# Probabilities of eight more batches turned by DMA, the selection's sums in a bank of their own, and one POOL block three steps later

## The chip, the cores and the metric

The kernel runs on one core of a Trainium2 chip. The metric is the device time of one execution in microseconds (us); less is better. The engines of the core run side by side, each with its own instruction queue in program order: TensorE (PE, matmuls; its weight loads are PEld), VectorE (DVE), ScalarE (ACT), GpSimd (POOL) and SyncE (SP, which here only issues DMAs). They wait for each other through semaphores.

## What is computed

A gated cross attention layer and a mixture of experts layer behind it, over 64 batches of 128 tokens of 256 features:

```python
x = x + tanh(g_xattn) * attention(layernorm(x), ctx, ctx)     # 16 heads of 16, rotary q and k
h = layernorm(x)
logits = silu(h @ router_w1) @ router_w2
probs = softmax(logits.T)                                      # one row per expert
w, idx = top_k(probs, 64); w = w / (w.sum() + 1e-9)            # 64 tokens per expert and batch
gate  = silu(h[idx] @ w1[e]);  value = h[idx] @ w2[e]          # 16 experts, 256 -> 512
out   = scatter_add(idx, ((gate * value) @ w3[e]) * w)         # 512 -> 256
x = x + tanh(g_ffn) * out
```

In this kernel a batch is one of the 64 sequences of `x`, each expert takes its best 64 tokens of it, and eight batches together form a group for the experts.

## The kernel before

Every float32 operand is split into a high and a low float16 half, and every product is made of three float16 matmuls (`three_pass`, L45). So each result that PE makes is copied out twice, by ACT (the high half, `high`, L1122) and by DVE or POOL (the low half).

**Two stages.** The first loop (batches up to 15) does attention alone and ends about 226 us into the span. Then come 128 units, `u` = 0 to 127; a unit is one expert on one group of eight batches (512 tokens). Units do the experts' matmuls, and the attention of batches 16 to 63 is woven between them: two units make a **round** `t` = 16 + u // 2, and a round has eight **steps** `s` = 0 to 7 (four hidden slices `f` of each of two units). Round t scores and weighs batch t, and works on the projections and the routing of its neighbours. From round 64 on only experts are left.

**The order on each engine is written out by hand** in four loops with the same `u`, `f`, `s`. Of a step, PE does `up_gate` (six matmuls of 512 columns into bank G), scores in odd steps, `up_value` (six into bank V), some attention work, `down` of the unit before (twelve of 256 columns into bank Y) and a `gather` for later. DVE does `weighted` (Y to SBUF, L1553), `gate` (L1568), `gated` (L1575) and its share of attention. ACT does `u_high`, `tokens`, `gate_tanh` (L1256) and its share. POOL does `u_low` (L688), `add_rows` (L699, a scattering DMA), and then one piece: `split_h` in step 0, `a_high` and `a_low` in step 1, the three parts of the rotation in steps 2, 3 and 4, `rstd` in step 6, `qk_low` in step 7. SP issues the other DMAs in an order of its own.

**The probabilities.** The exponentials `Pr` of a batch (four blocks c = 0 to 3 of four heads) have to be transposed before `weigh_v` can multiply them with V. Up to batch 23 PE does it (`turn_p`, L819: four float32 transposes into bank 1), then ACT and DVE split the bank into the halves of `PT` (DVE at L1385). From batch 24 on (`DMA_FROM`, `by_dma`) ACT and DVE split `Pr` in SBUF into `PS` (DVE at L1380) and a DMA transpose issued by SP turns both halves at once. `PS` lies in the buffer `w1_raw` (so the trace calls it `w_raw`), which is free only once the 16 experts' weights have been read.

**Weights.** In units 0 to 15 (rounds 16 to 23) each expert's three matrices are read raw (512 KB each), split by ACT (L1122, 128x1024) and DVE (L1361, 128x1024), written to DRAM as halves and used; later units read the halves back.

**The selection.** Once a unit, `select` (L993) sums up slots and gates for the expert's tokens with four small matmuls. Its result `sel` lies in the upper half of bank Y, beside the output of `down`; so it waits until `weighted` has emptied that bank, and the next `down` waits until DVE has read `sel` (`slots_of`, L1561).

**The gates.** Once a group (eight rounds), `split_weights` on POOL (L580 to L593, six instructions) splits the gates of the next group's tokens into three bfloat16 parts. It stands in step 1 of rounds 22, 30, 38, 46, 54, 62 and 70.

Three waits that the prediction follows: `bias_qk` on DVE in step 4 (L1468) waits for `rotate_sin` on POOL in step 3 (L626), since it overwrites its input; `project_v` on PE in step 6 waits for `route_act` on ACT (L1139), which reads the bank M that both use; `project_qk` on PE in step 3 waits for `add_att` on DVE (L1439), for the same bank.

## Time and profile before

| | us |
|---|---|
| median of 3 runs (2666.47 to 2668.77) | 2668.23 |
| the profiled execution's own time | 2667.05 |
| span of its trace | 2665.2 |
| PE busy | 2572.2 (97%) |
| PE weight loads | 1708.7 (64%) |
| POOL busy | 2081.5 (78%) |
| DVE busy | 1925.6 (72%) |
| ACT busy | 1569.2 (59%) |
| granted TensorE clock, mean | 0.989 |

The span goes from the first to the last instruction; the time of the execution is some 2 us longer. A matmul row of the trace has its whole latency as its length, while the next one starts before it ends: what a matmul costs PE is the distance of two starts, not its length. An idle time in square brackets at the end of a row is what the engine waited just before it, and for whom.

### The profile page before, as it was taken

To read this page: it belongs to the slowest core of one execution; us is meant where nothing else is said; L and a number is where in the kernel's file an instruction comes from. 1 tells how busy PE (TensorE), PEld (TensorE's weight loads), DVE (VectorE), ACT (ScalarE), POOL (GpSimd) and SP (SyncE) were. 2 spreads that over 40 slices of the span, in tenths; PEclk is the share of its full clock that TensorE was granted. 3 is DMA by queue.
4 is the path that set the end of the run, shared out by engine and by line. 5 is a ranking of instruction groups with operands and counts; after the bars stand their busy time and mean duration, and the time that the engine had idled before them with its cause. 6 is when DMAs were issued, how large, how long until landed. Compare 5 with 4: busy or idle time off the path is not lost. (4 is left out here: it accounts for less than half of the span.)

```text
span 2665.2 us, 61102 instructions
## 1 busy us (share of the span) xinstructions
PE 2572.2 (97%) x20640; PEld 1708.7 (64%) x20640; DVE 1925.6 (72%) x3665; ACT 1569.2 (59%) x3646; POOL 2081.5 (78%) x1994
## 2 busy tenths in 40 slices
PE   6888999999999999999999999999999999999997
PEld 4775666666666666666666666666666666666664
DVE  5887889777886877777787787878777655555543
ACT  5887676665665666566656656656665544444442
POOL 5776887878888888888888888888878776666666
PEclk8999999999999999999999999999999999999999
DMA  5876888879989989988987998899898755555554
GB/s 138 164 151 162 207 223 201 210 155 182 194 169 185 183 175 196 174 185 181 197 178 165 200 180 183 181 180 193 171 194 168 166 133 127 126 128 127 127 129 89
DMA packets 665651, 451.63 MB, mean 169 GB/s; under 512 B 499456, under 2 KB 608000, under 8 KB 665344
## 3 DMA queue, kind: packets, MB, share of 16 engines
q1 hardware_dynamic: 591616, 380.59, 56.8%
q0 software_dynamic: 73728, 67.14, 21.9%
q8 instruction: 169, 2.77, 0.4%
q14 instruction: 138, 1.13, 0.1%
HBM read 228.43 MB, written 100.66 MB: 123 GB/s over the span
## 5 line engine op out<-in xcount | busy, mean ns | idle before, releaser
L45 PE MATMUL bank<-X,W 128*128 128x512 f16 x6144 | 1458.4, 380 | 2.0 <-ACT X L1122 1.5
L699 POOL DMA_INDIRECT out_dram<-Y,slot_row x512 | 820.9, 1603 | 199.9 <-DVE Y L1553 115.9
L45 PEld LDWEIGHTS bank<-X,W 128*128 128x128 f16 x6144 | 582.8, 98 | 545.4 <-issue 2.2
L688 POOL TENSOR_TENSOR U<-sg,U 128x512 f16<-128x512 f32 x512 | 654.5, 1278 | 292.0 <-ACT U L1122 291.1
L45 PE MATMUL bank<-W,U 128*128 128x256 f16 x6144 | 757.5, 273 | 2.4 <-DVE Y L1553 1.7
L45 PEld LDWEIGHTS bank<-W,U 128*128 128x128 f16 x6144 | 590.4, 98 | 106.1 <-DVE Y L1553 2.6
L1122 ACT ACTIVATE U<-sg 128x512 f16<-128x512 f32 x512 | 323.9, 633 | 532.1 <-DVE sg L1575 529.2
L1568 DVE SCALAR_TENSOR_TENSOR sg<-sg,bank 128x512 f32<-128x512 f32 x512 | 350.9, 685 | 367.4 <-ACT sg L1256 364.2
L1256 ACT ACTIVATE sg<-bank 128x512 f32<-128x512 f32 x512 | 305.5, 597 | 296.7 <-PE bank L45 278.6
L1122 ACT ACTIVATE X<-bank 128x512 f16<-128x512 f32 (+1 forms) x513 | 302.0, 594 | 173.4 <-PE bank L952 161.8
L1575 DVE SCALAR_TENSOR_TENSOR sg<-bank,sg 128x512 f32<-128x512 f32 x512 | 349.9, 683 | 19.7 <-DVE sg L1568 0.9
L1553 DVE TENSOR_SCALAR Y<-bank,slots 128x256 f32<-128x256 f32 x512 | 245.1, 479 | 161.3 <-PE bank L45 159.2
L1150 ACT ACTIVATE Pr<-bank,mn 128x128 f32<-128x128 f32 x1024 | 291.3, 376 | 4.6 <-DVE mn L1374 4.5
L952 PE MATMUL bank<-pick,H 128*128 128x256 f16 x1024 | 195.0, 273 | 2.8 <-DVE pick L1542 1.4
L1542 DVE TENSOR_TENSOR pick<-POS,iota 128x512 f16<-128x512 f16 x128 | 179.4, 1404 | 0.0
L1374 DVE TENSOR_REDUCE mn<-bank 128x4 f32<-128x512 f32 x256 | 174.2, 680 | 1.1 <-PE bank L808 1.0
L45 PE MATMUL bank<-WT,xT 128*128 128x256 f16 x1152 | 155.3, 283 | 13.0 <-DVE xT L1418 6.4
L1380 DVE TENSOR_TENSOR w_raw<-Pr,w_raw 128x512 f16<-128x512 f32 x160 | 164.3, 1027 | 0.0
L45 PEld LDWEIGHTS bank<-V,PT 128*128 128x128 f16 x3072 | 111.9, 96 | 69.5 <-DVE PT L1385 26.5
L45 PEld LDWEIGHTS bank<-WT,xT 128*128 128x128 f16 x1152 | 109.9, 100 | 41.0 <-ACT r_z L1139 11.9
L45 PE MATMUL bank<-V,PT 128*128 128x17 f16 x3072 | 116.4, 172 | 19.1 <-DVE PT L1385 18.6
L626 POOL TENSOR_TENSOR rot_b<-qk,rope 128x256 f32<-128x256 f32 x128 | 115.4, 1120 | 0.0
(129 smaller groups left out, 2634.5 us busy)
## 6 DMA issues: line engine op xcount, KB each, us to landing
W<-w_split SPq DMA_DIRECT2D x336, 512.0 KB, 6.1
w_raw<-in_w_dram SPq DMA_DIRECT2D x48, 512.0 KB, 5.0
w_split<-W SPq DMA_DIRECT2D x48, 512.0 KB, 3.5
x_in<-in_x_dram SPq DMA_DIRECT2D x64, 128.0 KB, 4.0
c_in<-in_ctx_dram SPq DMA_DIRECT2D x64, 128.0 KB
x_res<-in_x_dram SPq DMA_DIRECT2D x64, 128.0 KB
out_dram<-x SPq DMA_DIRECT2D x64, 128.0 KB
out_dram<-Y,slot_row POOLq DMA_INDIRECT x512
```

Of the source, the lines that this page charges most:

```text
L45: mm = eng.matmul(out, stationary(a, k), moving(b, k), start=(first and n == 0), stop=(last and n == len(todo) - 1), skip_group_check=True)
L688: pool.tensor_tensor(U[:, u % 2, LO, f, :], sg[:, f % 2, :], U[:, u % 2, HI, f, :], ALU.subtract).then_inc(s_u_lo, 1)
L699: pool.indirect_dma_start(out=out_rows, out_offset=bass.IndirectOffsetOnAxis(ap=slot_row[:, u % 2, t:t + 1], axis=0), in_=Y[:, t, :], in_o ...
L952: mm = pe.matmul(dst[:, 256 * k:256 * (k + 1)], H[:, n % RING, half, k * P:(k + 1) * P], pick[:, q % 2, b // 2, :, b % 2, :], start=True, ...
L1122: return act.activation(out, in_, ACT.Copy, scale=scale)
L1150: a = act.activation(Pr[:, c % 2, h, :], S_bank(n, c)[:, h * P:(h + 1) * P], ACT.Exp, bias=mn[:, c % 2, h:h + 1], scale=-1.0)
L1256: act.activation(sg[:, f % 2, :], G_ps[:, :], ACT.Tanh, scale=0.5 / W_UP).then_inc(s_th_done, 1)
L1374: dve.tensor_reduce(mn[:, c % 2, :], S_bank(n, c)[:, :].rearrange("p (h k) -> p h k", h=4), AX_X, ALU.min).then_inc(s_min_done, 1)
L1542: dve.tensor_tensor(pick[:, q % 2, b2, :, :, :], pos.rearrange("p b i -> p i b").unsqueeze(3).broadcast_to([P, QE, 2, TOP]), iota[:, :].un ...
L1553: dve.tensor_scalar(Y[:, t, :], Y_ps[:, 0:D], slots[:, u % 2, t, 0:1], None, ALU.mult).then_inc(s_y_sb, 1)
L1568: dve.scalar_tensor_tensor(out=sg[:, f % 2, :], in0=sg[:, f % 2, :], scalar=1.0, in1=G_ps[:, :], op0=ALU.add, op1=ALU.mult).then_inc(s_gat ...
L1575: dve.scalar_tensor_tensor(out=sg[:, f % 2, :], in0=V_ps[:, :], scalar=0.5 / (W_UP * W_UP), in1=sg[:, f % 2, :], op0=ALU.mult, op1=ALU.mul ...
```

## The change

- `DMA_FROM` goes from START + 8 (batch 24) to START (batch 16): the eight batches 16 to 23 are turned by DMA too. The places of `p_high`, `p_low`, `weigh_v`, `divide`, `att_out`, `att_high` and `att_low` of these batches go with it, since all of them ask `by_dma`. On SP 32 transposes are added between the weight DMAs.
- `PS` gets a buffer of its own, since `w1_raw` is in use until round 23. The room comes from the ring of normalised tokens `H` (`RING` from 24 to 20 batches; `split_h` waits for the gather of the batch 20 before).
- `sel` moves to bank 1, which no transpose of probabilities uses any longer once batch 15 is done. `select` no longer waits for `weighted`, and `down` no longer for `slots_of`.
- `split_weights` on POOL moves from step 1 to step 5.
- `add_att` on DVE moves ahead of `weighted` in step 3.

```diff
--- before.py
+++ after.py
@@ -24,7 +24,7 @@
 
 ATT_UP = 16.0
 SEL = 6
-RING = 24
+RING = 20
 START = 16
 FIRST = -5
 HI, LO = 0, 1
@@ -167,8 +167,7 @@
         W3 = sb("W3", [P, 2, 2, FC, D], F16)
         parts = [W1, W2, W3]
         split = [nc.dram_tensor(f"w{i + 1}_split", [E, P, 2, D * F // P], F16).ap() for i in range(3)]
-        PS = raw[0][:, :, :].rearrange("p k f -> p (k f)").bitcast(F16).rearrange(
-            "p (b a h q) -> p b a h q", b=2, a=2, h=4)
+        PS = sb("PS", [P, 2, 2, 4, P], F16)
         XS = raw[1][:, :, :].rearrange("p k f -> p (k f)").bitcast(F16).rearrange(
             "p (b a k q) -> p b a k q", b=2, a=2, k=2 * K)
         pick = sb("pick", [P, 2, TILES, QE, 2, TOP], F16)
@@ -188,7 +187,7 @@
         G_ps, V_ps, Y_ps, X_ps = banks[4:8]
         first_banks = [X_ps, Y_ps, V_ps, G_ps]
         att_ps = small[:, 0:HEADS * (HD + 1)].rearrange("p (h d) -> p h d", d=HD + 1)
-        sel = Y_ps[:, D:D + TILES * 2 * SEL].rearrange("p (t b c) -> p t b c", t=TILES, b=2)
+        sel = banks[1][:, 0:TILES * 2 * SEL].rearrange("p (t b c) -> p t b c", t=TILES, b=2)
 
         def S_bank(n, c):
             return banks[0] if n >= START or c % 2 == 0 else banks[4]
@@ -196,7 +195,7 @@
         def PT_bank(n, c):
             return banks[1] if n >= START or c % 2 == 0 or (n, c) == (START - 1, 3) else banks[5]
 
-        DMA_FROM = START + E // 2
+        DMA_FROM = START
 
         def by_dma(n):
 
@@ -596,7 +595,7 @@
                 if has(n):
                     pool.wait_ge(s_h_sb, n + 1)
                     if n >= RING:
-                        pool.wait_ge(s_x_ps, 16 * (4 * (n // GB - 3) + 3) + 2 * (n % GB) + 2)
+                        pool.wait_ge(s_x_ps, 16 * (4 * ((n - RING) // GB) + 3) + 2 * ((n - RING) % GB) + 2)
                     pool.tensor_copy(H[:, n % RING, HI, :], h32[:, :]).then_inc(s_h_hi, 1)
                     pool.wait_ge(s_h_hi, n + 1)
                     pool.tensor_tensor(H[:, n % RING, LO, :], h32[:, :], H[:, n % RING, HI, :],
@@ -722,9 +721,6 @@
                     if s == 0:
                         split_h(t - 3)
                     if s == 1:
-                        g, k = routed(t - 2)
-                        if k == 0:
-                            split_weights(g)
                         a_high(t - 4)
                         a_low(t - 4)
                     if s == 2:
@@ -733,8 +729,12 @@
                         rotate_sin(t + 2)
                     if s == 4:
                         rotate_sum(t + 2)
-                    if s == 5 and not by_dma(t - 1):
-                        att_low(t - 1)
+                    if s == 5:
+                        if not by_dma(t - 1):
+                            att_low(t - 1)
+                        g, k = routed(t - 2)
+                        if k == 0:
+                            split_weights(g)
                     if s == 6:
                         rstd(t)
                         if by_dma(t - 1):
@@ -972,7 +972,6 @@
             def down(u, t):
                 if t == 0:
                     split_ready(pe, 2, u)
-                    pe.wait_ge(s_sel_sb, u + 1)
                 need(pe, s_y_sb, 4 * u + t)
                 for k in range(FC):
                     if t == 0:
@@ -987,7 +986,8 @@
                 if u % E == 0:
                     pe.wait_ge(s_aux_rows, u // E + 1)
                     pe.wait_ge(s_aux_col, 3 * (u // E + 1))
-                need(pe, s_y_sb, 4 * u)
+                if u == 0:
+                    pe.wait_ge(s_p_lo, 4 * START)
                 need(pe, s_sel_sb, u)
                 for t in range(TILES):
                     mm = pe.matmul(sel[:, t, :, :], pick[:, u // QE % 2, t, u % QE, :, :],
@@ -1153,8 +1153,6 @@
 
             def p_high(n, c):
                 if has(n) and by_dma(n):
-                    if turned(n, c) == 0:
-                        act.wait_ge(w_lo[0], E)
                     need(act, s_pT_in, 16 * (turned(n, c) - 1))
                     act.wait_ge(s_exp_done, 4 * n + c + 1)
                     high(PS[:, c % 2, HI, :, :], Pr[:, c % 2, :, :]).then_inc(s_ps_hi, 1)
@@ -1657,6 +1655,8 @@
                 for f in range(FC):
                     s = 4 * (u % 2) + f
                     g, k = routed(t)
+                    if s == 3:
+                        add_att(t - 2)
                     if s == 4:
                         bias_qk(t + 3)
                     if previous(u, f)[0] >= 1:
@@ -1677,8 +1677,6 @@
                         if by_dma(t):
                             p_low(t, 0)
                         x_moments(t + 5)
-                    if s == 3:
-                        add_att(t - 2)
                     if s == (4 if by_dma(t - 1) else 3):
                         divide(t - 1)
                         att_out(t - 1)
```

**PE, round 19, from `project_qk` in step 3** (`WT,xT` x12) over `select` in step 4 (`AUX,pick`) to the end of step 4. Before:

```order
L45 MATMUL bank<-WT,xT 128x256 x12
L45 MATMUL bank<-W,U 128x256 x12
L952 MATMUL bank<-pick,H 128x256 x2
L45 MATMUL bank<-X,W 128x512 x6
L993 MATMUL bank<-AUX,pick 128x12 x4
L45 MATMUL bank<-X,W 128x512 x6
L45 MATMUL bank<-V,PT 128x17 x12
L45 MATMUL bank<-rw,aT 128x16 x3
L45 MATMUL bank<-W,U 128x256 x12
L819 MATMUL bank<-ident,Pr 128x128 x4
```

Now, from one row earlier:

```order
L45 MATMUL bank<-V,PT 128x17 x12
L45 MATMUL bank<-WT,xT 128x256 x12
L45 MATMUL bank<-W,U 128x256 x12
L952 MATMUL bank<-pick,H 128x256 x2
L45 MATMUL bank<-X,W 128x512 x6
L993 MATMUL bank<-AUX,pick 128x12 x4
L45 MATMUL bank<-X,W 128x512 x6
L45 MATMUL bank<-rw,aT 128x16 x3
L45 MATMUL bank<-W,U 128x256 x12
L952 MATMUL bank<-pick,H 128x256 x2
```

`weigh_v` (`V,PT`) stands in step 3 and no longer in step 4, and the four transposes at the end of step 4 are gone (as are those of steps 0, 2 and 6).

**DVE, round 19, from the split of the weights in step 2** (`W<-w_raw,W`) on. Before:

```order
L1361 SCALAR_TENSOR_TENSOR W<-w_raw,W 128x1024
L1553 TENSOR_SCALAR Y<-bank,slots 128x256
L1439 SCALAR_TENSOR_TENSOR x<-bank,x_scale,x_res 128x256
L1424 RECIPROCAL den<-bank 128x16
L1430 SCALAR_TENSOR_TENSOR att<-bank,den 128x256
L1568 SCALAR_TENSOR_TENSOR sg<-sg,bank 128x512
L1374 TENSOR_REDUCE mn<-bank 128x4
L1575 SCALAR_TENSOR_TENSOR sg<-bank,sg 128x512
L1468 SCALAR_TENSOR_TENSOR qk<-bank,bqk 128x512
L1553 TENSOR_SCALAR Y<-bank,slots 128x256
L1385 TENSOR_TENSOR PT<-bank,PT 128x512
L1561 TENSOR_REDUCE slots<-bank 64x8 x2
```

Now:

```order
L1359 SCALAR_TENSOR_TENSOR W<-w_raw,W 128x1024
L1437 SCALAR_TENSOR_TENSOR x<-bank,x_scale,x_res 128x256
L1551 TENSOR_SCALAR Y<-bank,slots 128x256
L1566 SCALAR_TENSOR_TENSOR sg<-sg,bank 128x512
L1372 TENSOR_REDUCE mn<-bank 128x4
L1573 SCALAR_TENSOR_TENSOR sg<-bank,sg 128x512
L1466 SCALAR_TENSOR_TENSOR qk<-bank,bqk 128x512
L1551 TENSOR_SCALAR Y<-bank,slots 128x256
L1378 TENSOR_TENSOR PS<-Pr,PS 128x512
L1559 TENSOR_REDUCE slots<-bank 64x8 x2
L1422 RECIPROCAL den<-bank 128x16
L1428 SCALAR_TENSOR_TENSOR att<-bank,den 128x256
```

`x` (`add_att`) has changed places with `Y` (`weighted`); `den` and `att` (`divide`, `att_out`) stand in step 4 behind the two `slots`, ahead of the next `gate`; and the low half of the probabilities is made from `Pr` in SBUF, not from the bank.

**POOL, round 30.** Before, from `u_low` of step 1 to the end of step 2's `add_rows` (the first two `AUX` rows begin `split_weights`):

```order
L688 TENSOR_TENSOR U<-sg,U 128x512
L699 DMA out_dram<-Y,slot_row 8192x256
L580 CAST AUX<-rows_in 128x128x3
L583 CAST AUX<-WT 128x128
L586 TENSOR_TENSOR w_left<-WT,AUX 128x128
L588 CAST AUX<-w_left 128x128
L591 TENSOR_TENSOR w_left<-w_left,AUX 128x128
L593 CAST AUX<-w_left 128x128
L641 TENSOR_TENSOR aT<-r_a,zeros 128x128
L646 TENSOR_TENSOR aT<-r_a,aT 128x128
L688 TENSOR_TENSOR U<-sg,U 128x512
L699 DMA out_dram<-Y,slot_row 8192x256
```

Now, from step 4's `u_low` to step 6's:

```order
L687 TENSOR_TENSOR U<-sg,U 128x512
L698 DMA out_dram<-Y,slot_row 8192x256
L634 TENSOR_TENSOR rot_a<-rot_a,rot_b 128x512
L687 TENSOR_TENSOR U<-sg,U 128x512
L698 DMA out_dram<-Y,slot_row 8192x256
L579 CAST AUX<-rows_in 128x128x3
L582 CAST AUX<-WT 128x128
L585 TENSOR_TENSOR w_left<-WT,AUX 128x128
L587 CAST AUX<-w_left 128x128
L590 TENSOR_TENSOR w_left<-w_left,AUX 128x128
L592 CAST AUX<-w_left 128x128
L687 TENSOR_TENSOR U<-sg,U 128x512
```

The six instructions of `split_weights` stand behind `rot_b` (step 3) and the sum of the rotation (step 4), and ahead of step 6's `u_low` (`U<-sg,U`), its `add_rows` and `rstd`.

## Rows read from the trace of the kernel before

**Rows 1.** The page: busy time, share of the span and instructions.

```profile
PE 2572.2 (97%) x20640; PEld 1708.7 (64%) x20640; DVE 1925.6 (72%) x3665; ACT 1569.2 (59%) x3646; POOL 2081.5 (78%) x1994
```

**Rows 2.** Windows of a round, of the stretch after a long wait: length, busy, clock, DMA.

```profile
286.50:328.60 42.10, 41.11 (x334) 27.63 (x334) 35.90 (x58) 28.84 (x62) 33.94 (x30) 1.00 0.86 213
584.50:622.90 38.40, 38.40 (x316) 25.46 (x316) 27.20 (x51) 23.86 (x56) 31.89 (x31) 1.00 1.00 186
...
818.50:822.80 4.30, 4.30 (x25) 2.56 (x22) 2.82 (x8) 1.86 (x6) 3.54 (x3) 0.60 0.83 56
```

**Rows 3.** PE's waits, 244 to 584 us (rounds 16 to 23): total, times, longest.

```profile
PE bank L993 <- DVE Y L1553: 3.7, 6, 2.4
PE bank L45 <- ACT r_z L1139: 2.5, 7, 0.4
PE bank L45 <- DVE x L1439: 2.4, 5, 0.9
```

**Rows 4.** The same view from 584 to 2640 us.

```profile
PE bank L993 <- DVE Y L1553: 9.1, 10, 1.9
```

**Rows 5.** The same view of the whole span.

```profile
PE bank L45 <- DVE slots L1561: 0.5, 1, 0.5
```

**Rows 6.** PE's timeline in round 19: start, length, [idle before].

```profile
366.17 1.47 PE L45 MATMUL bank<-WT,xT 128*128 128x256 f16 x12 [0.35 <-DVE x L1439]
...
373.80 0.60 PE L819 MATMUL bank<-ident,Pr 128*128 128x128 f32 x4
374.23 0.38 PE L952 MATMUL bank<-pick,H 128*128 128x256 f16 x2
...
379.13 2.75 PE L45 MATMUL bank<-X,W 128*128 128x512 f16 x12
...
382.55 0.83 PE L45 MATMUL bank<-WT,xT 128*128 128x256 f16 x6 [0.38 <-ACT r_z L1139]
```

**Rows 7.** DVE's timeline in the same round, steps 3 and 4.

```profile
365.56 0.47 DVE L1439 SCALAR_TENSOR_TENSOR x<-bank,x_scale,x_res 128x256 f32<-128x256 f32 x1
...
369.56 0.69 DVE L1468 SCALAR_TENSOR_TENSOR qk<-bank,bqk 128x512 f32<-128x512 f32 x1 [1.13 <-POOL rot_b L626]
...
371.55 0.69 DVE L1568 SCALAR_TENSOR_TENSOR sg<-sg,bank 128x512 f32<-128x512 f32 x1
```

**Rows 8.** ACT's timeline in the same round, step 6.

```profile
382.22 0.28 ACT L1139 ACTIVATE r_z<-bank 128x128 f32<-128x128 f32 x1
```

**Rows 9.** Groups: `p_low` by either way: busy us, mean ns | idle before.

```profile
L1380 DVE TENSOR_TENSOR w_raw<-Pr,w_raw 128x512 f16<-128x512 f32 x160 | 164.3, 1027 | 0.0
...
L1385 DVE TENSOR_TENSOR PT<-bank,PT 128x512 f16<-128x512 f32 x96 | 64.9, 676 | 7.7 <-ACT PT L1122 6.1
```

**Rows 10.** POOL's timeline in round 30, step 1.

```profile
801.93 1.56 POOL L699 DMA_INDIRECT out_dram<-Y,slot_row  x1 [0.15 <-issue]
802.96 1.17 POOL L580 CAST AUX<-rows_in 128x384 bf16<-128x384 f32 x1
...
807.26 0.46 POOL L641 TENSOR_TENSOR aT<-r_a,zeros 128x128 f16<-128x128 f32 x1
```

**Rows 11.** PE's timeline in round 30, step 4.

```profile
818.30 0.26 PE L993 MATMUL bank<-AUX,pick 128*128 128x12 bf16 x4 [1.89 <-DVE Y L1553]
...
820.25 2.65 PE L45 MATMUL bank<-W,U 128*128 128x256 f16 x12
```

**Rows 12.** POOL's timeline in round 26, steps 5 to 7.

```profile
666.26 1.56 POOL L699 DMA_INDIRECT out_dram<-Y,slot_row  x1 [0.15 <-issue]
669.43 1.15 POOL L688 TENSOR_TENSOR U<-sg,U 128x512 f16<-128x512 f32 x1 [1.61 <-ACT U L1122]
...
679.82 1.36 POOL L688 TENSOR_TENSOR U<-sg,U 128x512 f16<-128x512 f32 x1 [0.22 <-ACT U L1122]
```

**Rows 13.** PE's timeline behind it, `down` in step 0 of round 27.

```profile
681.37 1.47 PE L45 MATMUL bank<-W,U 128*128 128x256 f16 x12
```

**Rows 14.** DMA issues by line: times, size, median us to landing.

```profile
w_raw<-in_w_dram SPq DMA_DIRECT2D x48, 512.0 KB, 5.0
```

## The prediction

> **What bounds the kernel now.** I read the page first: PE is busy for 97% of the span [rows 1], and no other engine comes near. So an edit is worth what it takes from PE's queue or from PE's waits, and a wait on another engine matters only where PE ends up waiting for it. Then I cut the woven part into rounds. A round of the batches that PE transposes takes 42.1 us, one of the batches that the DMA transposes 38.4 us, in which PE has no idle time at all (busy 38.40 of 38.40) [rows 2]. Of the difference of 3.7 us only part is the transposes, so I asked who PE waits for: in rounds 16 to 23 mainly for Y ahead of `select`, for ACT's `r_z` ahead of `project_v`, for DVE's `x` ahead of `project_qk` [rows 3]; later almost only for Y ahead of `select` [rows 4]. Last I read the engines' timelines around each of these waits.
>
> **Term 1, the transposes.** Four of them start at 373.80 and the next matmul at 374.23: 0.43 us for four [rows 6], though their row says 0.60. 32 such fours go: 32 x 0.43 = 13.8 us of PE's queue. The Trainium skill (TensorE: Matmul & The Clock Gate, Part 4: PE-mode transpose) gives a transpose about 275 ns inside a kernel. By that figure 128 transposes would be 35 us; it is the latency of one, which the rows confirm, and the distance of the starts decides.
>
> Does the gain stay? In a round 1.7 us leave PE's queue (4 x 0.43). With the 0.4 us that `select` waits in most of these rounds, a round would fall from 42.1 to 40.0 us if all else kept pace. It doesn't, at three places:
> - `project_v` in step 6. Its wait is set by ACT, which after `gate_tanh` first splits a weight matrix and only then reads bank M: `r_z` starts at 382.22 and PE goes on at 382.55, 3.42 us after step 6's `up_gate` began at 379.13 [rows 6, 8]. That distance stays. Before, the 0.3 us of `weigh_v` filled part of it; now `weigh_v` stands in step 7, on top. So 0.3 us come back.
> - `project_qk` in step 3 goes when DVE's `x` is out (365.56 + 0.47, PE at 366.17) [rows 6, 7]. `add_att` now stands one instruction earlier, which gives 0.4 us. But `p_low` in step 2 now reads two SBUF operands while POOL works: 1027 ns in the mean against 676 ns out of the bank [rows 9]. Net, DVE is there 0.1 to 0.4 us earlier, and PE would be 0.43 earlier: 0.2 us come back.
> - `up_gate` of step 5 needs step 4's `gate`. Now it starts at 371.55, some 2.2 us ahead of PE [rows 6, 7]. `weighted` of step 3 is 0.4 us later (behind `add_att`), so POOL's `add_rows`, its `rot_b` and the `bias_qk` that waits 1.13 us for it are 0.4 us later too [rows 7]; `divide` and `att_out` (0.65 us) now stand ahead of this `gate`; the split of `Pr` adds some tenths. PE comes 1.1 us earlier. So the 2.2 us of slack are used up, and I take 0.5 us of a new wait.
>
> A round thus falls to 40.0 + 0.3 + 0.2 + 0.5 = 41.0 us, 1.1 us less. For eight rounds, with 0.3 more in round 23, which splits no weights: **-9.1 us**. The bounds: nothing comes back (2.1 a round, -17), or DVE has no room at all (it is busy 35.90 of 42.10 already [rows 2], and four `p_low` at the worst add 1.4 us or more; -4).
>
> The added waits on SP: `turn_probabilities(t, 0)`, `(t, 1)` and `(t, 2)` now stand among the stores and loads of weights, each of which waits for DVE's split. Tightest is block 2: SP issues it only behind the split, store and load of step 6, and PE wants it in step 1 of the next round, some 11 us after the issue. A load of 512 KB lands 5.0 us after its issue [rows 14], and a transpose behind it a little later, so I cost the wait at nothing. The cover is 5 us. The DMA engines take it: their share is 0.86 here, and 1.00 in a round in which PE never waits [rows 2].
>
> **Term 2, `select` in the later rounds.** PE waits 9.1 us in 10 places for Y [rows 4]; the start of the next matmul shows about 0.16 us more each, as the pipeline runs empty: 10.7 us. Four are long, 1.9 us of idle time each (8.3 us with the drain), and are term 3. The six short ones go, and with some too short for the view I take **-2.7 us**. Nothing takes their place: `down` comes a whole `up_value` (1.3 us) behind `select` and asks for a Y that is older.
>
> **Term 3, the gates' split.** In round 30 `split_weights` keeps POOL from 802.96 to 807.26, 4.3 us [rows 10]. The pieces behind it are late, `rot_b` too; `bias_qk` on DVE waits for that, `weighted` stands behind `bias_qk`, and PE waits 1.89 us ahead of `select` [rows 11]. Then the granted clock falls: 0.60 in the 4.3 us from 818.5 on (the 1.2 GHz level for most of them), and `down` takes 2.65 us instead of 1.47 [rows 2, 11, 13]. That is about 1.6 us more; two of the four long waits of rounds 30 to 54 have it, and the one of 2.4 us in round 22 [rows 3].
>
> In step 5 the block comes after the whole rotation, so this chain is gone. What is late next: POOL is free from about 667.3 (1.03 us after `add_rows` starts [rows 10, 12]) to 669.43, 2.1 us, and has 0.22 us ahead of the `u_low` at 679.82 [rows 12]. So that `u_low` ends 4.3 - 2.1 - 0.2 = 2.0 us later. `down` in step 0 wants it for its last quarter, from 681.37 + 9 x 0.109 = 682.35 on, and it ends at 681.18 now [rows 12, 13]: 1.2 us of slack. PE waits 0.8 us there, 0.95 with the drain. At that length no wait of this trace was followed by a lower clock. Rounds 30, 38, 46, 54: 8.3 + 2 x 1.6 - 4 x 0.95 = **-7.7 us**. Round 22: 2.4 + 0.2 + 1.5 for the clock, less 0.5 (there the slack is larger): **-3.6 us**. Rounds 62 and 70 have no attention behind `rot_b` and stay. The bounds: no new wait (-15.6), or a wait as long as now, clock included (0).
>
> The Trainium skill (SBUF — State Buffer, SBUF: two separate sides) says that a DVE instruction with two SBUF inputs and a POOL instruction that reads SBUF lock each other out for a whole instruction. The 1027 ns against 676 ns [rows 9] agree. Taken to the end, it makes POOL's block in step 5 hold up DVE's `p_low` of step 6, and each `p_low` of rounds 16 to 23; the second is rival B.
>
> **Term 4, the end.** The last `down` no longer waits for `slots_of` (0.5 us [rows 5], with the drain and `select` itself 0.7): **-0.7 us**. The smaller ring costs nothing: the gather of the batch 20 before is three rounds old.
>
> **The sum**: -9.1 - 2.7 - 7.7 - 3.6 - 0.7 = -23.8 us. Against the profiled execution of 2667.05 us that is 2643.2; the median of the runs is 1.2 us higher, so **2644 us**.
>
> **Rivals.**
> - A, all of it is gained: DVE and ACT keep pace, rounds 16 to 23 give 2.1 us each (-17) and the POOL block costs no new wait (-15.6). For it: POOL and DVE start earlier wherever they wait for PE. Against it: ACT's distance of 3.42 us. -17 - 15.6 - 2.7 - 0.7 = -36, or a little less: 2632 to 2638. Chance 0.2.
> - B, DVE becomes the bound of rounds 16 to 23: each `p_low` meets POOL and DVE's idle time, 6.2 us a round [rows 2], is too split up to be used. Then these rounds give 0.5 us each (-4), the sum is -19, and with waits at `gate` that repeat in rounds 20 and 21, where routing is added, -15: 2649 to 2653. Chance 0.17.
> - C, the POOL block only moves its wait: `u_low` is late by more than 3 us (POOL instructions stretch beside DVE's), PE waits 2 us in step 0 of five rounds and the clock falls. Terms of the split give 0: 2655. Chance 0.08. It decides from where the wait comes near the 1.89 us of [rows 11].
> - D, slower than before: the transposes of block 2 land over 11 us after their issue, behind a store and a load each, since the 32 added ones lift the DMA share from 0.86 to about 1.0. PE then waits over 2 us in step 1 of eight rounds, and each such wait lowers the clock for another 1.6 us. To end above 2673 it takes 30 us, 3.7 a round. Chance 0.04. Against it: the share of 1.00 without a wait [rows 2].
> - E, the change doesn't do what it says, or gains and losses cancel: within 0.2%. The order shows the 32 fours gone, so little is left: 0.05.
>
> **How the numbers follow.** My own forecast has 0.46 (2639 to 2649). A measurement of this kernel can tell about 0.2% (5.3 us) from no change. Faster by more than that, below 2662.9: the forecast, A, B, C, 0.91. Same: E and the edge of C, 0.05. Slower: D, 0.04. The range from 2634 to 2655 us holds the forecast, half of A, B and half of C, and with that about 8 in 10.
>
> **What would show it.** In the new trace: no L819 row but one after 226 us; a round at 41 us (38 to 40 for A, 41.5 for B); no wait of `select`; PE's waits ahead of `project_v` at 0.6 to 0.7 us idle in steps 6, and a new one ahead of `up_gate` in steps 5 for DVE's `gate`; in step 0 of rounds 23, 31, 39, 47 and 55 a wait of `down` for POOL's `u_low` of 0.5 to 1 us, and a clock of 1.00 in those stretches; no wait of PE for `PT`. I would be wrong if DVE's slack in step 4 is not used up (A) or if DVE's `p_low` grows to 1.5 us everywhere (B).

## The result, and the profile after

The changed kernel takes 2660.6 us in the median (2655.7 to 2662.69 in six executions; a seventh, of 6740 us, stands apart from all others and is left out of the range and the ratio), against 2668.77 us for the kernel before beside it. The ratio is 0.9963, with a 95% interval from 0.9952 to 0.9973: some 10 us faster, where I had forecast 24, and outside my range (2634 to 2655 us). The profiled execution took 2655.7 us, its span is 2653.9 us.

PE is still the engine that is nearly full, and it has lost the 128 transposes; the busy line of the page, to be held against [rows 1]:

```profile
PE 2550.3 (96%) x20512; PEld 1688.5 (64%) x20512; DVE 1920.8 (72%) x3665; ACT 1566.4 (59%) x3646; POOL 2089.5 (79%) x1994
```

PE is busy 21.9 us less, but the span fell by 11.3 us only: half of what left PE's queue came back as idle time. The windows of a round tell where (the columns are those of [rows 2]; the first two rows answer to its first two, the third goes from the first `select`, in step 4 of round 16, to that in step 4 of round 24, the fourth on to that of round 60, and they are called rounds 16 to 23 and rounds 24 to 59 from here on; the fifth is the 4.3 us behind the wait for `u_low` in step 0 of round 31):

```profile
327.70:369.30 41.60, 39.27 (x319) 25.85 (x318) 34.99 (x57) 28.66 (x61) 34.62 (x31) 1.00 0.99 240
618.00:656.40 38.40, 38.40 (x316) 25.50 (x315) 29.70 (x51) 23.68 (x56) 31.70 (x30) 1.00 0.89 186
...
245.40:579.60 334.20, 315.06 (x2548) 207.43 (x2547) 287.29 (x489) 226.77 (x489) 280.10 (x246) 1.00 1.01 229
579.60:1976.10 1396.50, 1389.15 (x11318) 916.99 (x11317) 1077.93 (x2024) 851.67 (x2034) 1170.60 (x1103) 1.00 0.90 184
...
833.70:838.00 4.30, 4.24 (x39) 2.72 (x40) 2.98 (x7) 2.23 (x4) 3.98 (x5) 1.00 1.18 142
```

The same two stretches of the kernel before, which were not shown yet:

```profile
244.40:584.50 340.10, 330.19 (x2673) 221.66 (x2672) 282.54 (x491) 227.46 (x488) 276.20 (x246) 0.99 0.82 200
584.50:1986.70 1402.20, 1391.18 (x11319) 918.43 (x11319) 1088.69 (x2022) 854.18 (x2034) 1166.29 (x1103) 1.00 0.90 183
```

In rounds 16 to 23 PE's busy time falls by 15.1 us, but its idle time grows from 9.9 to 19.1 us. So these rounds give 5.9 us; rounds 24 to 59 give 5.7, all that is behind them 0.7, and what lies ahead of the first `select` is 1.0 us longer in this pair of traces. (Most of that is the first loop, whose code is the same: in the fourteen traces of this study the first `up_gate` of the woven part starts between 223.7 and 228.5 us, the first `select` between 242.3 and 247.5. So below I compare what comes from the first `select` on, called the woven part, and the medians beside it.)

Who PE waits for, 245 to 580 us (to be held against [rows 3]):

```profile
PE bank L45 <- ACT r_z L1139: 7.5, 7, 1.5
PE bank L45 <- DVE x L1437: 6.2, 6, 1.6
PE bank L45 <- POOL U L687: 2.1, 1, 2.1
PE bank L45 <- DVE sg L1566: 1.9, 7, 0.4
```

and from 580 to 2640 us (against [rows 4]):

```profile
PE bank L45 <- POOL U L687: 3.0, 4, 1.3
PE bank L45 <- DVE sg L1566: 1.5, 5, 0.5
...
PE bank L45 <- DVE Y L1551: 1.2, 2, 0.6
PE bank L45 <- DVE sg L1573: 0.9, 1, 0.9
```

No `select` stands in either list any more, and no wait for `PT` by DMA. The two waits for Y stand at 2637 and 2639 us, at the very end of the span, and the kernel before has the same ones there, behind 2640. But the two waits that were there already have grown: for `r_z` from 2.5 to 7.5 us, for `x` from 2.4 to 6.2 us. PE's timeline of the same steps of round 19 as in [rows 6]:

```profile
365.20 1.47 PE L45 MATMUL bank<-WT,xT 128*128 128x256 f16 x12 [1.11 <-DVE x L1437]
...
372.74 1.47 PE L45 MATMUL bank<-X,W 128*128 128x512 f16 x6 [0.25 <-DVE sg L1566]
...
377.74 2.75 PE L45 MATMUL bank<-X,W 128*128 128x512 f16 x12
381.45 0.83 PE L45 MATMUL bank<-WT,xT 128*128 128x256 f16 x6 [0.96 <-ACT r_z L1139]
```

`project_qk` waits 1.11 us instead of 0.35; `up_gate` of step 5 waits 0.25; `project_v` comes 3.71 us behind `up_gate` instead of 3.42. And this is DVE just ahead of that `x`, in steps 2 and 3 of round 19:

```profile
358.86 0.69 DVE L1573 SCALAR_TENSOR_TENSOR sg<-bank,sg 128x512 f32<-128x512 f32 x1
359.46 4.06 DVE L1540 TENSOR_TENSOR pick<-POS,iota 128x512 f16<-128x512 f16 x1
...
364.58 0.47 DVE L1437 SCALAR_TENSOR_TENSOR x<-bank,x_scale,x_res 128x256 f32<-128x256 f32 x1
```

with POOL beside it:

```profile
360.02 1.83 POOL L618 TENSOR_TENSOR rot_a<-qk,rope 128x512 f32<-128x512 f32 x1
361.25 1.71 POOL L687 TENSOR_TENSOR U<-sg,U 128x512 f16<-128x512 f32 x1
```

The `pick` operation, which makes the next selection matrices, takes 4.06 us where it takes 0.68 in other steps. It ends 0.56 us behind the end of POOL's pair (361.25 + 1.71 = 362.96), about its own length, as if it did nothing while the two POOL operations ran. In other rounds `pick` comes out in time, and the split of the weights behind it is held instead, here in round 18:

```profile
318.10 0.68 DVE L1540 TENSOR_TENSOR pick<-POS,iota 128x512 f16<-128x512 f16 x1
318.69 4.31 DVE L1359 SCALAR_TENSOR_TENSOR W<-w_raw,W 128x1024 f16<-128x1024 f32 x1
```

So in step 2 of all of rounds 17 to 23 one DVE operation of 4.05 to 4.38 us stands between the gated product and `x`. But the kernel before has such an operation too, in six of these seven rounds (2.17 to 3.39 us), here in round 19:

```profile
360.14 0.69 DVE L1575 SCALAR_TENSOR_TENSOR sg<-bank,sg 128x512 f32<-128x512 f32 x1
360.75 3.36 DVE L1542 TENSOR_TENSOR pick<-POS,iota 128x512 f16<-128x512 f16 x1
```

Was it this that ate the gain, when it was there all along? That is what the experiments had to settle, beside the price of each part.

### The profile page after: what moved, and what is told of

It reads as the page before. It is cut to its first block, busy times and chain, and to the rows that moved or that the text cites. A ratio compares the mean times of both kernels' runs of the same rounds, so it can differ in the third digit from the quotient of the medians.

```text
span 2653.9 us, 60753 instructions
## 1 busy us (share of the span) xinstructions
PE 2550.3 (96%) x20512; PEld 1688.5 (64%) x20512; DVE 1920.8 (72%) x3665; ACT 1566.4 (59%) x3646; POOL 2089.5 (79%) x1994
## 4 chain that ended last, share of the span: by engine, by line
PE 63%; issue 11%; POOL 10%; DVE 7%; ACT 3%; DMA 3%; SPq 2%; DVEq 0%; POOLq 0%; ACTq 0%
PE bank L45 58%; POOL out_dram L698 5%; PE bank L952 3%; DMA out_dram<-Y,slot_row 2%; POOL U L687 1%; PE bank L808 1%; DVE sg L1566 1%; DVE Y L1551 1%; DVE W L1359 1%; DVE PS L1378 1%; ACT sg L1254 1%; POOL rot_b L625 1%; SPq L478 1%; DVE sg L1573 1%; DVE pick L1540 1%
## 5 line engine op out<-in xcount | busy, mean ns | idle before, releaser
L687 POOL TENSOR_TENSOR U<-sg,U 128x512 f16<-128x512 f32 x512 | 673.4, 1315 | 251.5 <-ACT U L1122 251.2
L1540 DVE TENSOR_TENSOR pick<-POS,iota 128x512 f16<-128x512 f16 x128 | 193.9, 1517 | 0.0
L1378 DVE TENSOR_TENSOR PS<-Pr,PS 128x512 f16<-128x512 f32 x192 | 166.7, 868 | 0.0
L1122 ACT ACTIVATE PS<-Pr 128x512 f16<-128x512 f32 x192 | 120.0, 625 | 0.0
```

Of the source, the lines that this page charges most:

```text
L687: pool.tensor_tensor(U[:, u % 2, LO, f, :], sg[:, f % 2, :], U[:, u % 2, HI, f, :], ALU.subtract).then_inc(s_u_lo, 1)
L1122: return act.activation(out, in_, ACT.Copy, scale=scale)
L1378: dve.tensor_tensor(PS[:, c % 2, LO, :, :], Pr[:, c % 2, :, :], PS[:, c % 2, HI, :, :], ALU.subtract).then_inc(s_ps_lo, 1)
L1540: dve.tensor_tensor(pick[:, q % 2, b2, :, :, :], pos.rearrange("p b i -> p i b").unsqueeze(3).broadcast_to([P, QE, 2, TOP]), iota[:, :].un ...
```

## Experiments

Four kernels first, which undo one part of the change or do one alone (beside them the kernel before had 2665.58 us).

**The gates' split back in step 1** (four steps earlier than in the changed kernel, step 5; the title's "three" is a slip).

```diff
 if s == 1:
+    g, k = routed(t - 2)
+    if k == 0:
+        split_weights(g)
     a_high(t - 4)
...
 if s == 5:
     if not by_dma(t - 1):
         att_low(t - 1)
-    g, k = routed(t - 2)
-    if k == 0:
-        split_weights(g)
```

> The changed kernel with the gates' split back in step 1. Theory: the split has to be off the chain rot_b, bias_qk, gate of step 4; with select's bank free the long wait only moves from select to up_gate of step 5 (about 2.5 us in rounds 22, 30, 38, 46, 54, with falls of the clock), so 8 to 12 us slower than the changed kernel: ratio to before 0.999 to 1.002. Rival: the bank of its own was what cured the long wait of select, the place of the split is worth nothing: ratio 0.996 as the changed kernel.

Measured: 2658.47 us, ratio 0.9969 (0.9959 to 0.998). Its woven part is 6.1 us longer than the changed kernel's (2414.6 against 2408.5 us), 5.2 of them in rounds 24 to 59. The medians say less: held against the kernel before beside each, the two differ by 0.0006, some 1.6 us, and the intervals overlap (the trace is that of the slowest of the eight executions here, and of the fastest of six there). That is under the 8 to 12 us of the theory. The late rotation no longer reaches PE through Y and `select`, but through `bias_qk` itself (first line: one wait in each of rounds 30, 38, 46 and 54; round 22 has one of 2.8 us). The second line stands in rounds 36, 44 and 52, which have no split, and these three rounds make up 4.7 of the 5.2 us; after the 2.0 us in round 44 the granted clock fell as well. What ties them to the split isn't shown:

```profile
PE bank L45 <- DVE qk L1466: 4.2, 4, 1.1
PE bank L45 <- DVE sg L1573: 3.4, 3, 2.0
```

**`add_att` back behind `weighted`.**

```diff
-if s == 3:
-    add_att(t - 2)
 if s == 4:
     bias_qk(t + 3)
...
     x_moments(t + 5)
+if s == 3:
+    add_att(t - 2)
 if s == (4 if by_dma(t - 1) else 3):
```

> The changed kernel with add_att back behind weighted in step 3. Theory: the 0.4 us that add_att takes from weighted, add_rows, rot_b, bias_qk and the gate of step 4 make the new wait of 0.41 us ahead of up_gate in step 5; without them that wait goes, and project_qk in step 3 of rounds 16 to 23 waits 0.4 us longer: no change there, 3 to 4 us gained from round 24 on, ratio 0.995. Rival: project_qk is what counts, 3 us lost in rounds 16 to 23 and nothing gained later: ratio 0.9975.

Measured: 2649.91 us, ratio 0.9944 (0.993 to 0.9957), a woven part 4.6 us shorter than the changed kernel's (2403.9 us). This part of the change costs time, and from round 24 on it is what the theory had (3.4 us). With `add_att` first, `weighted` is late by one operation, and with it Y, POOL's `add_rows` and `rot_b`, and then `bias_qk` and the `gate` of step 4. Put back, `gate` is nearly gone from PE's waits in rounds 24 and later, and `x`, one operation later, has come in:

```profile
PE bank L45 <- DVE x L1437: 1.8, 4, 0.5
...
PE bank L45 <- DVE sg L1566: 0.2, 1, 0.2
```

**The selection's sums back in Y's bank**, with the waits of the kernel before.

```diff
-sel = banks[1][:, 0:TILES * 2 * SEL]
+sel = Y_ps[:, D:D + TILES * 2 * SEL]
...
     split_ready(pe, 2, u)
+    pe.wait_ge(s_sel_sb, u + 1)
...
-if u == 0:
-    pe.wait_ge(s_p_lo, 4 * START)
+need(pe, s_y_sb, 4 * u)
```

> The changed kernel with sel back in bank Y and both its waits. Theory: select in step 4 comes about 1.1 us ahead of Y in rounds 16 to 23, and part of that wait takes the place of the 0.41 us ahead of up_gate in step 5: 0.7 us a round, 6 us, and 3 us more from round 24 on: ratio 0.999 to 1.000. Rival: the wait ahead of up_gate in step 5 covers it, so the bank is worth nothing: ratio 0.9965.

Measured: 2667.54 us, ratio 1.0009 (1.0 to 1.0018): all of the gain is gone. The woven part is 13.3 us longer than the changed kernel's (2421.8 us), 3.9 in rounds 16 to 23, 8.6 in rounds 24 to 59 and 0.8 at the end. PE waits for Y at `select` for 7.4 us in rounds 16 to 23, and later:

```profile
PE bank L993 <- DVE Y L1551: 9.8, 14, 1.2
```

With the other parts of the change in place, Y is late more often than before (14 visible waits instead of the 10 of [rows 4]).

**Before, with the split in step 5 and nothing else.**

```diff
 if s == 1:
-    g, k = routed(t - 2)
-    if k == 0:
-        split_weights(g)
     a_high(t - 4)
...
+if s == 5:
+    if not by_dma(t - 1):
+        att_low(t - 1)
+    g, k = routed(t - 2)
+    if k == 0:
+        split_weights(g)
-if s == 5 and not by_dma(t - 1):
-    att_low(t - 1)
```

> The kernel before with only the gates' split moved to step 5. Theory: the five long waits of select and their falls of the clock (15.8 us) go, u_low in step 0 costs about 0.9 us of wait in five rounds: 10 to 11 us less, ratio 0.996. Then the split's place alone is worth all that the whole change gains. Rival: the new wait for u_low costs as much as the old one: ratio 1.000.

Measured: 2659.92 us, ratio 0.9977 (0.9968 to 0.9986). The woven part is 7.9 us shorter than that of the kernel before (2412.9 against 2420.8), 1.7 in rounds 16 to 23 and 6.1 in rounds 24 to 59. So the split's place alone gives as much as two thirds of the whole change (less than the 10 to 11 us of the theory), and the transposes and the bank together gave little on top: something else held rounds 16 to 23.

The next four kernels go after that something in the changed kernel (the kernel before beside them: 2668.09 us).

**`divide` and `att_out` behind the `gate` of their step.**

```diff
-if s == (4 if by_dma(t - 1) else 3):
-    divide(t - 1)
-    att_out(t - 1)
...
+if s == 3 and not by_dma(t - 1):
+    divide(t - 1)
+    att_out(t - 1)
 gate(u, f)
+if s == 4 and by_dma(t - 1):
+    divide(t - 1)
+    att_out(t - 1)
```

> The changed kernel with divide and att_out behind the gate of step 4 instead of ahead of it. Theory: the gate of step 4 comes 0.65 us earlier, so the wait of 0.41 us ahead of up_gate in step 5 goes in every round that has it (3.0 us in rounds 16 to 23, 3.9 us later); in rounds 16 to 23 the wait for ACT's r_z in step 6 takes some of it back: 4 to 6 us less than the changed kernel, ratio to before 0.9945. Rival: the new wait in step 5 is only a place where lateness shows, and moves on to step 6: ratio 0.996.

Measured: 2657.21 us, ratio 0.9955 (0.9941 to 0.9969). The woven part (2409.1 us) is not shorter. PE's wait for `gate` in step 5 is gone, and the same time is lost for the gated product, one operation later on DVE: 5.2 us in 6 places instead of 1.6 in 2. The wait follows DVE's queue, whatever stands in it last.

**ACT's router instruction ahead of the weights' split in step 6.**

```diff
+if s == 6:
+    route_act(t - 3)
 if f in (1, 2) and u + 1 < E:
     weights(f - 1, u + 1)
...
 if s == 6:
-    route_act(t - 3)
     exps(t, 3)
```

> The changed kernel with route_act ahead of the weights' split on ACT in step 6. Theory: the wait of 1.1 us for r_z ahead of project_v, which grew from 0.53 us as weigh_v left step 6, goes in rounds 16 to 22 and nothing else is late by then: 7 us less, ratio 0.9935. Rival: DVE's chain from step 2 to step 5 sets the round, PE only waits longer for x in step 3: ratio 0.996.

Measured: 2657.27 us, ratio 0.9959 (0.9946 to 0.9973); rounds 16 to 23 are 2.8 us shorter (331.4 us). The wait for `r_z` falls from 7.5 to 1.1 us, and some of that turns up again, 0.7 us each at `x` and at POOL's `u_low`. PE's busy time also grows by 1.8 us in this trace, as the granted clock is 0.50 (the 1.2 GHz level) in the 3.4 us behind the wait of 2.8 us for `u_low`:

```profile
PE bank L45 <- DVE x L1438: 6.9, 6, 2.2
PE bank L45 <- POOL U L687: 2.8, 1, 2.8
...
PE bank L45 <- ACT r_z L1139: 1.1, 2, 0.5
```

**`pick` one step later, behind the `gate` of step 3 or 7 and ahead of the gated product.**

```diff
+if f == 3 and i + 1 < QE and q + 1 < NQ:
+    picks(q + 1, i + 1)
 if s == 1:
     minima(t, 1)
...
 gated(u, f)
-if f == 2 and i + 1 < QE and q + 1 < NQ:
-    picks(q + 1, i + 1)
```

> The changed kernel with the pick of every third slice moved behind the gate of the fourth (steps 3 and 7 instead of 2 and 6). Theory: the 4.06 us that the pick takes in step 2 beside POOL's rotation (0.68 us alone) start the chain add_att, weighted, add_rows, rot_b, bias_qk, gate that ends in the wait of step 5; in step 3 POOL is idle, so the pick takes 0.7 us. From round 24 on that chain is 2 us earlier: 4 us less. In rounds 16 to 23 the split of weights behind the pick also reads two SBUF operands and is held up in its place, so nothing or 1 us: ratio 0.9945. Rival: the pick is held up in step 3 as well (rot_b): ratio 0.997 to 0.998.

Measured: **2636.87 us**, ratio 0.988 (0.9865 to 0.9895). DVE's timeline of step 2 of round 19 in this kernel:

```profile
352.16 0.69 DVE L1573 SCALAR_TENSOR_TENSOR sg<-bank,sg 128x512 f32<-128x512 f32 x1
352.77 1.22 DVE L1359 SCALAR_TENSOR_TENSOR W<-w_raw,W 128x1024 f16<-128x1024 f32 x1
353.90 0.48 DVE L1437 SCALAR_TENSOR_TENSOR x<-bank,x_scale,x_res 128x256 f32<-128x256 f32 x1
...
356.25 0.69 DVE L1566 SCALAR_TENSOR_TENSOR sg<-sg,bank 128x512 f32<-128x512 f32 x1 [1.48 <-ACT sg L1254]
```

and POOL's:

```profile
353.53 1.82 POOL L618 TENSOR_TENSOR rot_a<-qk,rope 128x512 f32<-128x512 f32 x1
355.07 1.39 POOL L687 TENSOR_TENSOR U<-sg,U 128x512 f16<-128x512 f32 x1
```

The weights' split now starts 0.76 us ahead of `rot_a`, and takes 1.22 us. `x` follows while `rot_a` runs and takes its usual 0.48 (one of its operands is in PSUM), and DVE then idles 1.48 us. The window of rounds 16 to 23:

```profile
242.30:564.40 322.10, 312.88 (x2549) 207.45 (x2547) 267.43 (x489) 226.99 (x489) 278.71 (x247) 1.00 1.04 238
```

DVE is busy 19.9 us less than in the changed kernel (267.43 against 287.29) with the same operations, and the rounds are 12.1 us shorter. In none of rounds 17 to 23 is an operation of step 2 held any more. Rounds 24 to 59 are 5.4 us shorter. PE no longer waits for `x` at all. The theory had its 4 us from round 24 on about right, and missed rounds 16 to 23: it expected the weights' split to be held in `pick`'s place, and nothing or 1 us there.

**That move together with the three before it** (`add_att` back, `divide` and `att_out` late, the router first). The diff is the sum of theirs.

> All at once on the changed kernel: add_att back behind weighted, divide and att_out behind the gate, route_act ahead of the weights' split, pick in steps 3 and 7. Theory: the four act at different places of the chain; rounds 16 to 23 lose the wait for r_z and step 5's, the later rounds all but the split's: 20 us below before plus the changed kernel's part, 2640, ratio 0.990. Rival: one chain bounds all, and the four together give no more than the best alone: 0.994.

Measured: 2636.87 us, ratio 0.9882 (0.9867 to 0.9897), the same as with `pick` alone. In the traces the woven part is 2.4 us shorter (2388.5 against 2391.0), all of it in rounds 16 to 23 (319.7 us); the medians don't show it. `add_att`'s place cost 4.6 us in the changed kernel; once `pick` is away, the other three together are worth 2.4 us at the most. The hold is back here: in step 2 of rounds 17 to 20 the weights' split takes 4.49 to 4.75 us, and in three of them PE waits 0.92 to 1.06 us for `x`, which stands behind it.

The last four ask whether `pick` held the kernel before as well, and what each part is worth without it (the kernel before beside them: 2666.26 us).

**`pick` moved, in the kernel before.** The edit is that of the kernel of 2636.87 us, so `pick` stands ahead of the gated product here too, not behind it as the lines below have it.

> The kernel before, with the DVE operation that makes the next selection matrices (pick, 128x512) moved from step 2 or 6 to step 3 or 7, behind the gated product. In the trace of before that operation is stretched in step 2 as well, to 3.36 us at the most against 0.68 us alone; in the changed kernel to 4.06 us. Theory 1, the stretched operation cost the changed kernel far more than the kernel before, because there select's wait and the four transposes hid most of it: before falls by 3 to 8 us only, to 2660 to 2665 us, and the change is then worth 23 to 28 us once the operation stands elsewhere. Theory 2, it cost both alike: before falls by about 20 us like the changed kernel did, to 2648 us, and the change is worth about 10 us with or without it, so that my over-estimate has another cause.

Measured: 2664.69 us, ratio 0.9998 (0.9989 to 1.0007): nothing, less still than the 3 to 8 us of theory 1, and 17 us above theory 2. On the same chip the changed kernel with this edit and the router first (it stands below, 2636.7 us) is 28.0 us faster, as theory 1 had it for the difference (23 to 28 us); held against the kernel before beside each, the one with this edit alone is 0.0118 faster, some 31 us. DVE and POOL in step 2 of round 19 show why it gave nothing:

```profile
359.12 0.69 DVE L1575 SCALAR_TENSOR_TENSOR sg<-bank,sg 128x512 f32<-128x512 f32 x1
359.73 3.90 DVE L1361 SCALAR_TENSOR_TENSOR W<-w_raw,W 128x1024 f16<-128x1024 f32 x1
```

```profile
359.60 1.83 POOL L619 TENSOR_TENSOR rot_a<-qk,rope 128x512 f32<-128x512 f32 x1
360.87 1.67 POOL L688 TENSOR_TENSOR U<-sg,U 128x512 f16<-128x512 f32 x1
```

`rot_a` starts 0.48 us after the gated product here, in the changed kernel 1.16 us after it (360.02 and 358.86), with `pick` moved 1.37 (353.53 and 352.16). An operation right behind the gated product starts 0.6 us after it. In the kernel before that is too late whichever operation it is, and the split of the weights takes over the hold (3.90 us; 3.83 to 3.96 in six of rounds 17 to 23). In the changed kernel there is room for one operation ahead of `rot_a`, and `pick` used it up. What waits behind the hold in the kernel before is also shielded by another wait, that of `select`:

```profile
PE bank L993 <- DVE Y L1553: 5.3, 7, 3.1
```

**The split's place, with `pick` moved.** The edit is that of the first experiment.

> The changed kernel with pick in step 3 or 7 (2636.9 us), and the gates' split on POOL put back in step 1. It prices the split's place once the stretched operation is out of the way. Theory 1, my term 3 holds there: rounds 22, 30, 38, 46 and 54 lose about 2 us each and more where the clock falls, +8 to +12 us, 2645 to 2649. Theory 2, without select's wait for Y the late rotation has slack of its own and the place hardly matters: +0 to +4 us, 2637 to 2641. With pick in step 2 it was +6 us in the woven part and +2 in the medians.

Measured: 2645.74 us, ratio 0.9921 (0.9907 to 0.9934): 9.0 us more than 2636.7 (the last kernel below, on the same chip, which has the router first as well) and 8.9 more than 2636.87, as theory 1 had it, 7.5 in the woven part. Rounds 22, 30, 38, 46 and 54 are 1.1 to 1.9 us longer each, and PE waits 3.7 us for `qk` and 2.0 for `gate` from round 24 on, both absent without the edit.

**The bank of the sums, with `pick` moved.** The edit is that of the third experiment.

> The changed kernel with pick in step 3 or 7 (2636.9 us), and the selection's sums put back in Y's bank, with their waits. Theory 1, select's wait for Y is a cost by itself of 13 us or more, as with pick in step 2: 2649 to 2652 us, and my term 2 plus select's part of term 1 and 4 (some 6 us) is too small. Theory 2, most of what the bank gave there came from the stretched pick, which delays Y, and without it the bank is worth the 2.7 + 0.7 us of the prediction and some tenths a round: 2640 to 2644 us.

Measured: 2644.83 us, ratio 0.9919 (0.9905 to 0.9932), 8.1 us more than 2636.7, between the two theories and nearer to the second. In the traces rounds 16 to 23 are the same (322.2 us), rounds 24 to 59 are 6.2 us longer and the end 0.7. Together with 0.4 us in rounds 60 to 78 that makes some 7.4 us, of the 13.3 that the bank was worth in the changed kernel. The other 5.9 went when `pick` did, which fits with Y standing behind the hold in DVE's queue; 7.4 are the bank's own.

**The router first, with `pick` moved.**

> The changed kernel with pick in step 3 or 7 (2636.9 us), and ACT's router instruction (r_z and the rest) ahead of the split of a weight matrix in step 6. PE waits 7.1 us for r_z in rounds 16 to 23 of the kernel with pick alone moved, and hardly for anything else there. Theory 1, that wait is the last one of these rounds: they fall by about 0.7 us each, 2631 to 2633 us. Theory 2, DVE's chain through x stands right behind it, as it did when three moves were made together (3.5 us for x): 2635 to 2638 us.

Measured: 2636.7 us, ratio 0.989 (0.9874 to 0.9905). The wait for `r_z` in rounds 16 to 23 falls from 5.9 to 1.1 us, and these rounds get 0.8 us shorter, no more. Other waits take its place (1.0 us for the gated product among them):

```profile
PE bank L45 <- POOL U L687: 2.7, 1, 2.7
PE bank L45 <- DVE x L1438: 1.2, 2, 0.6
PE bank L45 <- DVE sg L1567: 1.2, 3, 0.5
```

Theory 2 holds. And the wait for `x` is the hold once more. DVE and POOL in step 2 of round 18:

```profile
313.29 4.65 DVE L1360 SCALAR_TENSOR_TENSOR W<-w_raw,W 128x1024 f16<-128x1024 f32 x1
```

```profile
313.90 1.84 POOL L618 TENSOR_TENSOR rot_a<-qk,rope 128x512 f32<-128x512 f32 x1
```

With the router first, the split starts only 0.45 to 0.66 us ahead of `rot_a` in rounds 17, 18 and 20, and takes 4.49 to 4.69 us; PE waits for `x` behind two of these three, and nowhere else. In rounds 19, 21, 22 and 23 it starts 0.74 us ahead or more and takes 1.22. I read `r_z`, `x` and the gates as parts of one loop of PE, ACT, DVE and POOL, in which a wait for one can't be taken away alone; that is not shown beyond these exchanges.

## Why the prediction was wrong

In us, stretch by stretch; the last column compares the two kernels in which `pick` is out of the way:

| | predicted | after - before | both with `pick` moved |
|---|---|---|---|
| rounds 16 to 23 | -12.7 | 334.2 - 340.1 = -5.9 | 322.1 - 337.7 = -15.6 |
| rounds 24 to 59 | -10.4 | 1396.5 - 1402.2 = -5.7 | 1391.1 - 1402.1 = -11.0 |
| behind them | -0.7 | 677.8 - 678.5 = -0.7 | 677.7 - 678.9 = -1.2 |

- **Term 1, the removal itself: right.** 128 transposes gone were to free 13.8 us of PE's queue; PE's busy time in rounds 16 to 23 fell by 15.1, and the 1.3 us left are near the 1.5 that I had put down to the low clock of round 22. Of L819 only the last four of batch 15 are left behind 226 us (231.4 to 231.8), as foreseen, and no DMA was late: the DMA share rose to 1.01 without a wait for `PT`.
- **Term 1, what comes back: the step that failed.** I wrote that DVE's `x` would be "there 0.1 to 0.4 us earlier" and took 0.2 us a round for it, and 0.3 for `project_v`. Idle time for `x` grew by 3.8 us in eight rounds, not 1.6, that for `r_z` by 5.0, not 2.4. The new wait for `gate` in step 5 came as foreseen, but smaller: 1.9 us of idle time (3.0 with the drain) for the 4.0 that I had taken. Behind `x` stands the step that I left out: I priced DVE's operations one by one, and did not ask what DVE stood at in step 2. A held operation of 3.36 us was in the trace of before, and it ends when POOL's pair ends, however early DVE gets there: counted from the `select` of round 18 (328.6 and 327.7 us), the gated product of round 19 starts 0.4 us earlier in the changed kernel, but `pick` ends 0.3 us later (35.8 against 35.5 us), so that `x` gains 0.1 us in spite of its new place. And PE, rid of its transposes, was there to wait for it. That the hold was the cause is shown by the kernel with `pick` moved: nothing is held in its rounds 17 to 23, PE's wait for `x` is gone and rounds 16 to 23 are 12.1 us shorter; in the last kernel PE waits for `x` only behind a split that is held again. The wait for `r_z` is another matter. With `pick` moved it is 0.68 us in rounds 16 to 19 against 0.39 before, the 0.3 that I had; it is 1.07 and 1.48 in rounds 20 and 21, which stays open. Of its growth of 5.0 us 1.6 went with `pick`.
- **Term 1, round 22 (under term 3): wrong.** I took 0.5 us for `u_low` in step 0 of round 23, since "there the slack is larger". PE waits 2.1 us there. DVE's and POOL's operations meet in that step too: the router's product on DVE (L1391) takes 3.15 us there, as below for another round.
- **Term 2, `select`: its waits are gone as predicted, but "nothing takes their place" was wrong.** From round 24 on PE waits for `gate` in step 5, most in rounds 31, 38, 39, 47 and 55 (1.5 us of idle time, 3.9 by the starts of the matmuls in all rounds), and 0.9 us for the gated product in round 44 (0.5 before). I had seen the chain that makes `gate` late, `add_att` ahead of `weighted`, and used it for rounds 16 to 23 alone. The kernel with `add_att` put back shows its price: 4.6 us.
- **Term 3, rounds 30 to 54: right in kind and size.** `down` in step 0 waits for `u_low` in four places, 3.0 us of idle time together; I had 4 x 0.8. The clock stays at 1.00 (the last of the windows above). The place itself I had at 11.3 us. It is worth 5.7 us in the medians of the kernel before (7.9 in the woven part), 1.6 to 6.1 in the changed kernel, and 9.0 once `pick` is moved.
- **Term 4: right**, -0.7.
- **Rivals.** B had the engine, but not the operation. By time alone C (2655 us) and E (from 2663 on) lie nearer than its 2649 to 2653. B had each `p_low` stretched in rounds 16 to 23. That is not what happened, as the groups answering to [rows 9] show:

```profile
L1378 DVE TENSOR_TENSOR PS<-Pr,PS 128x512 f16<-128x512 f32 x192 | 166.7, 868 | 0.0
...
L1383 DVE TENSOR_TENSOR PT<-bank,PT 128x512 f16<-128x512 f32 x64 | 43.1, 673 | 8.8 <-ACT PT L1122 7.2
```

With the 32 of the new rounds the mean of `p_low` fell from 1027 to 868 ns. Of C one wait came, the 2.1 us in step 0 of round 23, with the clock at 1.00 behind it; D did not occur. A's full gain (36 us) did not come either, not even with `pick` moved (28 us).

The Trainium skill (SBUF — State Buffer, SBUF: two separate sides) says that a DVE instruction with two SBUF inputs and a POOL instruction that reads SBUF shut each other out. I cited that rule in term 3 and asked it only about the instructions that the change adds. The runs agree with it in what is held: the held ones, `pick` and the split of the weights, read two SBUF operands, and `x`, with one operand in PSUM, kept its 0.48 us beside the same `rot_a`. They go beyond it in one point, the hold across both of POOL's operations. Asked about every DVE operation on the way to PE, in the kernel before as well, it would have pointed at L1542.

**What stays open.** The medians of the changed kernel and of the one with `pick` moved differ by 23.7 us, their woven parts in the two traces by 17.6; the traced execution of the changed kernel was the fastest of its six, and the first `select` comes 3.1 us earlier in the second, 2.7 of them already there at the first `up_gate`. Why the first loop's length varies was not tried, nor why POOL's `rot_a` comes 0.7 to 1.1 us later behind the gated product in the changed kernel. What bounds rounds 16 to 23 of the fastest kernel (PE still idles 9.2 of 322.1 us) is known only as a loop through all four engines.

## What to carry to other kernels

Before work is taken from the engine that is nearly full, look along the other engines' chains that feed it for operations that last a multiple of their usual time, and ask what their end is tied to: here such an operation cost nothing while another wait covered it, and took more than half of the gain once the cover was gone. A move of one operation that gave nothing before a change (2664.69 against 2666.26 us) gave 23.7 us after it, so small moves should be tried again after each large one. And where the order of two operations is changed, follow both of them in every stage in which the new order holds, not only in the stage for which it was made.

## What the runs showed of the hardware

- A DVE operation with two SBUF operands can be held across both of two POOL operations that follow each other, not only across one: 3.36 to 4.75 us for operations of 0.68 and 1.21 us. It then ends about its own length behind POOL's second. Started 0.76 us ahead of POOL's first (352.77 and 353.53), it takes its normal 1.22 us. At 0.56 us ahead (359.46 and 360.02) `pick` was held all the same, though it needs only 0.68. In the fourteen traces the lead alone told which it would be: of the `pick`s and weights' splits that start around `rot_a`, all 50 with a lead of 0.73 us or more kept their length, and all 207 with less (down to a start 0.3 us behind it) were held, the short `pick` and the longer split alike. (POOL's starts are rough, so that the number is one for these rows only.)
- The hold meets short operations as hard as long ones. In step 0 of round 31 the router's product, 0.28 us where it is alone, took 2.42 beside POOL's operations, and the `u_low` at their end is what PE waits for. DVE and POOL there:

```profile
831.36 2.42 DVE L1391 SCALAR_TENSOR_TENSOR r_a<-r_t,r_z 128x128 f32<-128x128 f32 x1
```

```profile
831.28 1.23 POOL L681 TENSOR_TENSOR KS<-rot_a,KS 128x256 f16<-128x256 f32 x1
831.90 1.71 POOL L687 TENSOR_TENSOR U<-sg,U 128x512 f16<-128x512 f32 x1
```

- An idle time of PE of 2.06 us (before 521.98, in step 0 of round 23) was followed by a granted clock of 1.00, the 2.4 GHz level, while the 1.89 us of [rows 11] were followed by 0.60. In other kernels of this study a wait of 2.06 or 2.07 us at the same place was followed by 0.50. So the length of one wait did not decide alone; what did was not tried.
